# Splitting layer 0's values in three by the upper halves of float32 words, with the engines' orders laid anew

## The chip, the cores and the metric

The kernel runs on one core of one Trainium2 chip. The metric is the device time of one launch in microseconds. TensorE is called PE here, VectorE DVE, ScalarE ACT, GpSimd POOL and the DMA queue's engine SP.

## The reference, cut to what matters

Eight graphs of 1024 nodes with 128 features pass four residual layers; each layer reads relu(layernorm(x)) and adds its result to x. Layer 0 is a graph attention with 8 heads of 32 features, followed by a second attention over the joined heads (the kernel calls it layer 1). Two more single-head attentions (its layers 2 and 3) and a degree-normalised aggregation with two batch norms (its layer 4) follow. The part that the change touches is the first:

```python
h = jnp.einsum('bnf,hfd->bhnd', x, W1)
e = jax.nn.leaky_relu(f1[..., :, None] + f2[..., None, :], ALPHA)
e = jnp.where(mask[:, None, :, :], e, NEG)
att = jax.nn.softmax(e, axis=-1)
hp = jnp.einsum('bhij,bhjd->bhid', att, h)
```

A leaky relu of a sum has two branches, and in each the exponential is a product of a row factor and a column factor. So the softmax sum over a row's neighbours is two sums of column-scaled values: one over all neighbours, one over those on one side of a threshold.

## The kernel before, in words

**Work of layer 0.** For each head two sets of 33 columns (32 values and the factor itself, for the denominator) are made, one for each branch, in float32. The matrices that multiply them hold only 0 and a constant, as fp8: the adjacency, transposed (`AT`), and the adjacency under the threshold's comparison (`early.M`). To keep float32's accuracy each value is split into three bf16 parts: high, middle and low, and each product is three matmuls that add up in PSUM. `mask` (line 1203) multiplies the adjacency with all heads' second set at once, 24 matmuls of 264 columns for each of 8 row tiles; `head` (line 1220) multiplies one head's masked matrix with both sets, 96 matmuls of 66 columns for each half, 16 halves.

**The split** runs for each of two parts: part 0 (the set that `mask` needs) and part 1. `val` on DVE (lines 886 and 887) writes float32 values `Vf0`; `cut1` on ACT (line 597) copies them to bf16, high; `cut1` on DVE (line 906) takes this from the float32 values in place; `cut2` on ACT (line 603) copies the rest to bf16, middle; `cut2` on DVE (line 913) writes the low part. Semaphores `v_full`, `v_hi`, `v_rest` and `v_mid` hand over between the two engines, and `v_ready` releases PE. A part has 128 x 2112 elements. The three bf16 parts lie in `V0`, apart from `Vf0`; ACT later drains the heads' sums into `Vf0` (line 628).

**The order.** Each engine's order is written out by hand as a list of steps, read by `order` and run by `run`. A step's letter says whose it is: L is a graph in its late layers 2 to 4, A the next graph in layers 0 and 1, C the one after it, whose adjacency is converted and transposed and whose first steps of layer 0 are done ahead. An engine runs its list in order, and every dependence is a semaphore wait. Ahead of the loop C alone and A with C run, then a loop of three turns with two graphs each, then L with A, then L alone. So part 0's values, and `cut1 0`, belong to the end of the list (C), and `cut2 0` opens the next (A). `sel` compares (DVE, line 924, five tiles; ACT, line 614, three) and then masks with the adjacency (DVE, line 931). `wt` makes the late layers' weight tiles on DVE (line 943) and multiplies them on PE (line 1255); `post2` and `post3` finish a layer on DVE (from line 1001), `ln` and `lin` make the next norm, `comb1` to `comb3` join the heads (lines 966 to 988), `gcut1` and `gcut2` (lines 1024 and 1029) split layer 4's values, and `gagg` (line 1280) aggregates them. Line 1155 transposes a layer's input. `degrees` is seven small operations of DVE (lines 779 to 785). POOL broadcasts a head's row for `sel` and reduces ranges over partitions. DVE counts its own chained operations: `go` issues one, `sync` waits for all so far, `link` does both, and `CHAIN_FIRST` and `CHAIN_TURN` hold their number ahead of the loop and in one turn.

Of the kernel before, what the change touches and what calls it, by code (L numbers as in the profile page):

```python
# [65 lines left out]
L ln 2 0, A cut2 0, A sel 0, C conv 0, L ln 2 1, A mask 0, L lin 2, A mask 1, A cut1 1, L tp 2, A mask 2,
L proj 2, L rows 2, L arg 2, L mean 2, C conv 1, A cut2 1, A mask 3, A sel 1, L out1 2, A mask 4,
A mask 5, L post3 2 0, A mask 6, L post3 2 1, A mask 7, L ln 3 0, A head 0 0, L ln 3 1, A head 0 1,
A sel 2, A head 1 0, L lin 3, A head 1 1, A sel 3, L tp 3, A head 2 0, A head 2 1, A sel 4, L proj 3,
A head 3 0, L arg 3, A sel 5, L out1 3, A head 3 1, L post3 3 0, C conv 2, C conv 3, L post3 3 1,  # L70
A head 4 0, A head 4 1, A sel 6, L ln 4 0, L ln 4 1, A sel 7, A head 5 0, L lin 4, A head 5 1, C conv 4,
A head 6 0, L tp 4, C conv 5, L gproj, A head 6 1, L gcut1 0, A comb3 0, L gcut2 0, A head 7 0,
A head 7 1, L gagg 0, L gagg 1, L gagg 2, L gagg 3, A tp 1 0, L gagg 4, C conv 6, A comb3 1, L gagg 5,
A tp 1 1, L gagg 6, L gagg 7, A proj 1, C ln 0 0, L gcut1 1, L gcut2 1, C conv 7, A rows 1, A arg 1,
# [1298 lines left out]
```

## Time and profile before

| | us |
|---|---|
| median of 3 runs | 1856.38 |
| lowest and highest | 1854.93, 1861.3 |
| the profiled execution | 1856.12 |
| its span, first to last instruction | 1854.2 |
| PE busy in the span | 1531.4 (83%) |
| DVE busy | 1413.7 (76%) |
| ACT busy | 917.7 (49%) |
| mean granted TensorE clock | 0.920 of full |

The profile follows one execution. A busy share is an average over stretches with different limits, so it is read together with the waits (what an engine stood for), the chain of work that ended last, and the timeline of each engine (every instruction, merged where alike, with its start, length and the idle time ahead of it). Matmuls overlap, so their pace is a group's length divided by its count.

### The profile page before, as it was taken

To read this page: it belongs to the slowest core of one execution; us is meant where nothing else is said; L and a number is where in the kernel's file an instruction comes from. 1 tells how busy PE (TensorE), PEld (TensorE's weight loads), DVE (VectorE), ACT (ScalarE), POOL (GpSimd) and SP (SyncE) were. 2 spreads that over 40 slices of the span, in tenths; PEclk is the share of its full clock that TensorE was granted. 3 is DMA by queue.
4 is the path that set the end of the run, shared out by engine and by line. 5 is a ranking of instruction groups with operands and counts; after the bars stand their busy time and mean duration, and the time that the engine had idled before them with its cause. 6 is when DMAs were issued, how large, how long until landed. Compare 5 with 4: busy or idle time off the path is not lost.

```text
span 1854.2 us, 51868 instructions
## 1 busy us (share of the span) xinstructions
PE 1531.4 (83%) x21620; PEld 1314.8 (71%) x21620; DVE 1413.7 (76%) x2535; ACT 917.7 (49%) x1788; POOL 198.1 (11%) x171
## 2 busy tenths in 40 slices
PE   1695699897989699897989799897989799884677
PEld 1495579874987579874987579874987589864553
DVE  3587799957998589968998589957998589955324
ACT  4553645547554645647554645637554645522314
POOL 2020111021002010021002010021002011000000
PEclk9897899998999899998999899998999999997778
DMA  5001000200011100210011100200001000004003
GB/s 163 24 26 36 12 24 3 71 35 18 9 37 36 36 24 3 71 35 23 4 37 36 36 24 3 71 35 12 14 26 46 12 1 2 3 12 147 1 4 91
DMA packets 45777, 60.40 MB, mean 33 GB/s; under 512 B 4577, under 2 KB 34529, under 8 KB 45537
## 3 DMA queue, kind: packets, MB, share of 16 engines
q1 hardware_dynamic: 45536, 56.98, 10.2%
q8 instruction: 178, 2.92, 0.7%
q14 instruction: 63, 0.51, 0.1%
HBM read 45.81 MB, written 11.01 MB: 31 GB/s over the span
## 4 chain that ended last, share of the span: by engine, by line
PE 50%; DVE 30%; issue 12%; ACT 6%; DMA 1%; SPq 0%; POOL 0%; DVEq 0%; POOLq 0%; ACTq 0%
PE early_mps L1220 12%; PE late_gen L1255 8%; PE early_mps L1203 7%; PE early_mps L1255 5%; PE late_gen L1313 4%; DVE early_m L924 4%; PE early_gen L1167 4%; DVE late_ring L943 3%; DVE early_m L931 2%; PE late_gen L1291 2%; PE early_gen L1255 2%; DVE xres L1017 1%; DVE early_hn L952 1%; DVE early_vf L913 1%; PE late_gen L1155 1%
## 5 line engine op out<-in xcount | busy, mean ns | idle before, releaser
L1220 PE MATMUL early_mps<-early_vf,early_m 128*128 128x66 bf16 x12288 | 407.3, 195 | 42.2 <-ACT early_vf L628 26.3
L1220 PEld LDWEIGHTS early_mps<-early_vf,early_m 128*128 128x128 fp8e4 x12288 | 403.1, 99 | 49.7 <-issue 48.9
L1203 PE MATMUL early_mps<-early_vf,ADJ 128*128 128x264 bf16 x1536 | 203.7, 294 | 79.3 <-DVE early_vf L913 74.7
L1255 PE MATMUL late_gen<-late_hn,late_ring 128*128 128x129 f32 x2048 | 232.8, 276 | 24.0 <-DVE late_ring L943 24.0
L1255 PEld LDWEIGHTS late_gen<-late_hn,late_ring 128*128 128x128 f32 x2048 | 229.9, 192 | 27.9 <-DVE late_ring L943 18.2
L924 DVE TENSOR_SCALAR early_m<-early_fb,early_nf 128x1024 fp8e4<-128x1024 f32 x320 | 236.8, 807 | 15.7 <-issue 9.5
L1203 PEld LDWEIGHTS early_mps<-early_vf,ADJ 128*128 128x128 fp8e4 x1536 | 153.3, 101 | 124.9 <-issue 83.2
L614 ACT ACTIVATE early_m<-early_fb,early_bigf 128x1024 uint8<-128x1024 f32 x192 | 206.2, 1140 | 30.2 <-PE early_mps L1220 26.5
L943 DVE SCALAR_TENSOR_TENSOR late_ring<-late_ht,late_fac,ADJ 128x1024 f32<-128x1024 f32 x128 | 155.7, 1275 | 3.2 <-PE late_gen L1255 3.2
L931 DVE TENSOR_TENSOR early_m<-early_m,ADJ 128x1024 uint32<-128x1024 uint32 x128 | 151.8, 1228 | 2.3
L465 POOL PARTITION_BROADCAST early_fb<-early_rows x64 | 90.2, 1410 | 480.7 <-DVE early_m L931 467.8
L943 DVE SCALAR_TENSOR_TENSOR early_m<-early_fb,early_fac,ADJ 128x1024 f32<-128x1024 f32 x64 | 80.0, 1279 | 76.5 <-PE early_gen L1255 76.5
L487 POOL CAST ADJ<-ADJ 128x1024 fp8e4<-128x1024 bf16 x64 | 84.9, 1326 | 308.6 <-PE late_gen L1280 267.6
L512 ACT ACTIVATE late_un<-late_gen 128x387 f32<-128x387 f32 (+1 forms) x48 | 21.2, 457 | 184.2 <-PE late_gen L1255 184.2
L1255 PE MATMUL early_mps<-early_vf,early_m 128*128 128x129 f32 x768 | 98.6, 279 | 2.4 <-DVE early_m L943 2.4
L1313 PE MATMUL late_gen<-ADJ,late_ring 128*128 128x512 fp8e4 x384 | 97.9, 421 | 0.0
L1280 PE MATMUL late_gen<-late_ring,ADJ 128*128 128x128 bf16 x1536 | 89.6, 221 | 9.6 <-DVE late_ring L1029 9.4
L531 ACT ACTIVATE ADJ<-tps 128x1024 fp8e4<-128x1024 bf16 x64 | 65.1, 1017 | 61.8 <-PE tps L1142 60.7
L1280 PEld LDWEIGHTS late_gen<-late_ring,ADJ 128*128 128x128 fp8e4 x1536 | 87.8, 99 | 10.5 <-issue 10.4
L1255 PEld LDWEIGHTS early_mps<-early_vf,early_m 128*128 128x128 f32 x768 | 92.2, 194 | 2.6 <-issue 2.5
L512 ACT ACTIVATE late_hn<-late_gen 128x387 f32<-128x387 f32 (+2 forms) x64 | 30.8, 492 | 121.4 <-PE late_gen L1313 94.7
L628 ACT ACTIVATE early_vf<-early_mps 128x264 f32<-128x264 f32 x128 | 48.8, 384 | 83.1 <-PE early_mps L1220 83.0
(241 smaller groups left out, 2302.0 us busy)
## 6 DMA issues: line engine op xcount, KB each, us to landing
adj_in<-in_adj SPq DMA_DIRECT2D x64, 512.0 KB, 3.9
xres<-in_x SPq DMA_DIRECT2D x8, 512.0 KB, 4.5
gt_dram<-late_hn SPq DMA_DIRECT2D x7, 512.0 KB, 3.3
early_vf<-gt_dram SPq DMA_DIRECT2D x14, 256.0 KB, 4.8
x_dram<-xres SPq DMA_DIRECT2D x6, 512.0 KB, 5.5
ADJ<-x_dram SPq DMA_DIRECT2D x6, 512.0 KB, 8.0
out<-ADJ SPq DMA_DIRECT2D x12, 256.0 KB, 3.4
out<-xres SPq DMA_DIRECT2D x4, 256.0 KB, 3.7
```

Source lines behind the costliest of these rows:

```text
L465: nc.gpsimd.partition_broadcast(early.Fb[:, h % 2, :], early.rows[q:q + 1, h // 4, :])\
L487: nc.gpsimd.tensor_copy(A8[:, g.par, t, :], A16[:, t, :], saturate=False).then_inc(prep.S["a8_done"], 1)
L614: last = nc.scalar.activation(early.M[:, h % 2, t, :].bitcast(U8), early.Fb[:, h % 2, :], ACT.Relu, bias=early.bigf2[:, k:k + 1], scale=ST ...
L924: go(nc.vector.tensor_scalar(early.M[:, h % 2, t, :], early.Fb[:, h % 2, :], early.nf2[:, k:k + 1], None, ALU.is_ge, saturate=False))
L931: nc.vector.tensor_tensor(m, m, a, ALU.bitwise_and).then_inc(early.S["mplus"], 1)
L943: nc.vector.scalar_tensor_tensor(st.ring[:, n % RING, :], fb_of(layer), st.fac[:, 1, j:j + 1], AT[:, g.par, j, :].bitcast(U8), ALU.max, AL ...
L1167: last = nc.tensor.matmul(o[:, (t - t0) * width:(t - t0 + 1) * width], ch[k][:, t * P:(t + 1) * P], WX[layer][k], start=(k == 0), stop=(k ...
L1203: last = nc.tensor.matmul(early.mps[:, i % 2, 0:H * E], AT[:, g.par, j, i * P:(i + 1) * P], V0[:, j, :, q, E:2 * E], start=(j == 0 and q = ...
L1220: last = nc.tensor.matmul(early.mps[:, k % 2, i * 2 * E:(i + 1) * 2 * E], early.M[:, h % 2, j, (HT * f + i) * P:(HT * f + i + 1) * P], V0[ ...
L1255: last = nc.tensor.matmul(banks[b][:, c:c + E1], tile[:, i * P:(i + 1) * P], st.V1[:, j, :], start=(j == 0 and i == tiles[0]), stop=(j == ...
L1280: last = nc.tensor.matmul(o[:, 0:F], A8[:, g.par, j, i * P:(i + 1) * P], V3[:, j, q, :], start=(j == 0 and q == 0), stop=(j == NT - 1 and ...
L1313: last = nc.tensor.matmul(o, V3[:, j, q, :], AT[:, g.par, j, f * HALF:(f + 1) * HALF], start=(j == 0 and q == 0), stop=(j == NT - 1 and q ...
```

## The change

The float32 values get one more head slot, `VS` words instead of `VF`: head h's values lie in slot h + 1, and ACT drains head h's sums into slot h, which the values of head h - 1 no longer need. A float32 word's upper 16 bits are a bf16 number (the value cut off, not rounded). `upper` views them where they lie, with a step of two bf16 elements. High is that view of the values, middle that view of the rest, and only low is written as bf16. The rest goes to a place of its own instead of over the values. So the four ACT copies of a graph are gone, with the semaphores between the engines; DVE's `cut1` waits for itself instead (`link`), which raises the counts. Layer 1's buffers move behind the longer values. The matmuls read `V0[q]`, two of three of them with a step.

```diff
-        Vf0 = early.vf[:, 0:VF].rearrange("p (t h c) -> p t h c", t=NT, h=H)
-        V0 = early.vf[:, VF:].bitcast(BF16).rearrange("p (t h q c) -> p t h q c", t=NT, h=H, q=3)
+        def upper(ap):
+            return ap.bitcast(BF16).rearrange("p (t n two) -> p t n two", t=NT, two=2)[:, :, :, 1]
+
+        values0, rest0 = early.vf[:, 0:VS], early.vf[:, VS:VS + VF]
+        slots0 = values0.rearrange("p (t h c) -> p t h c", t=NT, h=H + 1)
+        Vf0, S0 = slots0[:, :, 1:, :], slots0[:, :, 0:H, :]
+        R0 = rest0.rearrange("p (t h c) -> p t h c", t=NT, h=H)
+        hi0 = upper(values0).rearrange("p t (h c) -> p t h c", h=H + 1)[:, :, 1:, :]
+        mid0 = upper(rest0).rearrange("p t (h c) -> p t h c", h=H)
+        low0 = early.vf[:, VS + VF:].bitcast(BF16).rearrange("p (t h c) -> p t h c", t=NT, h=H)
+        V0 = (hi0, mid0, low0)
...
-            def cut1(g, k):
-
-                wait(early, g, "v_full", k + 1)
-                nc.scalar.activation(V0[:, :, :, 0, part_of(k)], Vf0[:, :, :, part_of(k)], ACT.Copy)\
-                    .then_inc(early.S["v_hi"], 1)
-
-            def cut2(g, k):
-
-                wait(early, g, "v_rest", k + 1)
-                nc.scalar.activation(V0[:, :, :, 1, part_of(k)], Vf0[:, :, :, part_of(k)], ACT.Copy)\
-                    .then_inc(early.S["v_mid"], 1)
...
-                nc.scalar.activation(Vf0[:, HT * f:HT * (f + 1), h, :],
+                nc.scalar.activation(S0[:, HT * f:HT * (f + 1), h, :],
...
-                wait(early, g, "v_hi", k + 1)
                 c = part_of(k)
-                nc.vector.tensor_tensor(Vf0[:, :, :, c], Vf0[:, :, :, c], V0[:, :, :, 0, c], ALU.subtract)\
-                    .then_inc(early.S["v_rest"], 1)
+                link(nc.vector.tensor_tensor(R0[:, :, :, c], Vf0[:, :, :, c], hi0[:, :, :, c], ALU.subtract))
...
-                wait(early, g, "v_mid", k + 1)
                 c = part_of(k)
-                nc.vector.tensor_tensor(V0[:, :, :, 2, c], Vf0[:, :, :, c], V0[:, :, :, 1, c], ALU.subtract)\
+                nc.vector.tensor_tensor(low0[:, :, :, c], R0[:, :, :, c], mid0[:, :, :, c], ALU.subtract)\
                     .then_inc(early.S["v_ready"], 1)
...
-                                V0[:, j, h, q, :], start=(j == 0 and q == 0), stop=(j == NT - 1 and q == 2))
+                                V0[q][:, j, h, :], start=(j == 0 and q == 0), stop=(j == NT - 1 and q == 2))
```

All four orders are laid anew. DVE's, of which the end (from `A val 1` on) keeps its steps but for `C lin 0`:

```diff
-A cut2 0, L ln 2 0, L ln 2 1, A val 0 1, L lin 2, A sel 0, L rows 2, A cut1 1, L rng 2, L arg 2, L val 2,
-L wt 2 0, L wt 2 1, A cut2 1, L wt 2 2, L wt 2 3, A sel 1, L post2 2 0, L post2 2 1, L post3 2 0,
...
-L wt 3 1, L wt 3 2, L wt 3 3, A sel 5, L post2 3 0, L post2 3 1, L post3 3 0, L post3 3 1, L ln 4 0,
-L ln 4 1, A sel 6, L lin 4, A sel 7, A comb1 0, A comb2 0, L gcut1 0, A comb3 0, L gcut2 0, A comb1 1,
...
+A cut2 0, L ln 2 0, L ln 2 1, L lin 2, A sel 0, A sel 1, L rows 2, L rng 2, L arg 2, L val 2, L wt 2 0,
+L wt 2 1, L wt 2 2, L wt 2 3, A val 0 1, A cut1 1, A cut2 1, L post2 2 0, L post2 2 1, L post3 2 0,
...
+L wt 3 1, A sel 5, L wt 3 2, L wt 3 3, A sel 6, L post2 3 0, L post2 3 1, L post3 3 0, L post3 3 1,
+L ln 4 0, L ln 4 1, A comb1 0, L lin 4, A sel 7, A comb2 0, L gcut1 0, A comb3 0, L gcut2 0, A comb1 1,
```

On PE layer 3's four pairs of weight tiles move from behind `A head 3 1` to behind `A head 4 1`, `L tp 4` from ahead of `A head 6 1` to behind it, and `A mean 1` from ahead of `L gout` to behind `C tr 0`. On ACT `A sel 1` moves from behind `A mask 3` to the front beside `A sel 0`, `A sel 6` ahead of `L out1 3`, `A sel 7` stays ahead of a head drain (`A head 5 1` instead of `A head 5 0`), `C lin 0` moves ahead of `L gout`, and conversions (`C conv`) are spread otherwise. On POOL the broadcast that belongs to `A sel 1` moves ahead of layer 2's range reduction.

## Rows read from the trace of the kernel before

**Rows 1.** The page's totals: busy us (share of the span) and instructions, by engine.
```profile
PE 1531.4 (83%) x21620; PEld 1314.8 (71%) x21620; DVE 1413.7 (76%) x2535; ACT 917.7 (49%) x1788; POOL 198.1 (11%) x171
```

**Rows 2.** The chain that ended last, shares of the span by engine.
```profile
PE 50%; DVE 30%; issue 12%; ACT 6%; DMA 1%; SPq 0%; POOL 0%; DVEq 0%; POOLq 0%; ACTq 0%
```

**Rows 3.** Windows: stretch, its us, busy us (count) of PE, PEld, DVE, ACT, POOL.
```profile
857.00:1067.00 210.00, 184.86 (x2689) 161.49 (x2690) 172.13 (x308) 113.03 (x222) 25.11 (x20) 0.93 0.10 30
```

**Rows 4.** The waits: engine, line, releaser, total us, times, longest.
```profile
PE early_mps L1203 <- DVE early_vf L913: 74.7, 8, 11.4
...
DVE early_vf L906 <- ACT early_vf L597: 20.2, 9, 3.0
```

**Rows 5.** Timeline of DVE at the split: start us, length us, instruction, idle before.
```profile
845.68 2.28 DVE L887 TENSOR_TENSOR early_vf<-early_hn,early_fac 128x2048 f32<-128x2048 f32 x1
...
850.10 2.36 DVE L906 TENSOR_TENSOR early_vf<-early_vf 128x2112 f32<-128x2112 f32 x1 [2.14 <-ACT early_vf L597]
...
853.65 0.17 DVE L785 TENSOR_TENSOR rc<-rcr,rc 128x8 bf16<-128x8 f32 x1
...
854.54 2.36 DVE L913 TENSOR_TENSOR early_vf<-early_vf 128x2112 bf16<-128x2112 f32 x1 [0.72 <-ACT early_vf L603]
```

**Rows 6.** Timeline of ACT at the split.
```profile
848.05 2.02 ACT L597 ACTIVATE early_vf<-early_vf 128x2112 bf16<-128x2112 f32 x1 [0.84 <-DVEq L892]
...
852.49 2.02 ACT L603 ACTIVATE early_vf<-early_vf 128x2112 bf16<-128x2112 f32 x1 [1.15 <-DVE early_vf L906]
```

**Rows 7.** Timeline of PE in the same graph and at the next one's start.
```profile
857.05 4.49 PE L1203 MATMUL early_mps<-early_vf,ADJ 128*128 128x264 bf16 x24 [9.16 <-DVE early_vf L913]
...
875.31 3.03 PE L1203 MATMUL early_mps<-early_vf,ADJ 128*128 128x264 bf16 x24
...
915.25 3.12 PE L1220 MATMUL early_mps<-early_vf,early_m 128*128 128x66 bf16 x96 [0.67 <-DVE early_m L931]
...
933.29 14.56 PE L1255 MATMUL late_gen<-late_hn,late_ring 128*128 128x129 f32 x128 [1.45 <-DVE late_ring L943]
...
964.48 5.32 PE L1220 MATMUL early_mps<-early_vf,early_m 128*128 128x66 bf16 x96 [3.77 <-ACT early_vf L628]
...
981.72 4.18 PE L1280 MATMUL late_gen<-late_ring,ADJ 128*128 128x128 bf16 x72
...
994.37 1.09 PE L1155 MATMUL early_gen<-ident,early_hn 128*128 128x128 f32 x8 [0.89 <-DVE early_hn L988]
...
1066.99 5.26 PE L1203 MATMUL early_mps<-early_vf,ADJ 128*128 128x264 bf16 x24 [10.91 <-DVE early_vf L913]
```

**Rows 8.** Timeline of DVE, layer 3's post-processing and the last split before the aggregation.
```profile
947.96 1.15 DVE L1001 TENSOR_TENSOR late_rden<-late_un,emp 128x4 f32<-128x4 f32 x1 [0.23 <-ACT late_un L512]
...
968.14 1.25 DVE L966 TENSOR_TENSOR early_dn<-early_dn,early_vf 128x1056 f32<-128x1056 f32 x1
...
980.36 1.22 DVE L1029 TENSOR_TENSOR late_ring<-late_ring 128x1024 bf16<-128x1024 f32 x1
```

**Rows 9.** Timeline of DVE at the split after the loop's turn.
```profile
1064.39 2.36 DVE L913 TENSOR_TENSOR early_vf<-early_vf 128x2112 bf16<-128x2112 f32 x1 [2.79 <-issue]
```

**Rows 10.** The page's costliest groups: two weight loads.
```profile
L1220 PEld LDWEIGHTS early_mps<-early_vf,early_m 128*128 128x128 fp8e4 x12288 | 403.1, 99 | 49.7 <-issue 48.9
...
L1255 PEld LDWEIGHTS late_gen<-late_hn,late_ring 128*128 128x128 f32 x2048 | 229.9, 192 | 27.9 <-DVE late_ring L943 18.2
```

**Rows 11.** Timeline of DVE around layer 2's start and end.
```profile
862.98 3.40 DVE L924 TENSOR_SCALAR early_m<-early_fb,early_nf 128x1024 fp8e4<-128x1024 f32 x5
...
866.41 2.36 DVE L931 TENSOR_TENSOR early_m<-early_m,ADJ 128x1024 uint32<-128x1024 uint32 x2
...
869.78 0.16 DVE L823 TENSOR_TENSOR late_csum<-late_csum 128x1 f32<-128x1 f32 x1 [1.01 <-ACT late_ht L514]
...
873.99 0.17 DVE L840 TENSOR_REDUCE late_f2r<-late_hn 128x1 f32<-128x8 f32 x1 [1.46 <-ACT late_hn L512]
...
895.70 0.15 DVE L1001 TENSOR_TENSOR late_rden<-late_un,emp 128x4 f32<-128x4 f32 x1
```

More of the change, by code:

```diff
@@ L64 @@
+A mean 1, A wt 1 0, C tr 1, A wt 1 1, C tr 2, A wt 1 2, A wt 1 3, C tr 3, C tp 0, C tr 4, C proj 0,
+C rows 0, C tr 5, C mean 0, C tr 6, C tr 7
 """,
     act="""
[L66 to L74, printed above, removed]
@@ L75 @@
-L gstat, L gq, C ln 0 1, L gout, C tr 0, C tr 1, C lin 0, C tr 2, A mean 1, A out1 1, C tr 3, C tp 0,
-A post3 1 0, C proj 0, A post3 1 1, C tr 4, C rows 0, C arg 0, C tr 5, C tr 6, C cut1 0, C tr 7,
-C mean 0
+A sel 0, A sel 1, L ln 2 0, L ln 2 1, A mask 0, L lin 2, A mask 1, L tp 2, A mask 2, C conv 0, L proj 2,
+A mask 3, L rows 2, L arg 2, L mean 2, C conv 1, A mask 4, L out1 2, L post3 2 0, A mask 5, C conv 2,
+C conv 3, A mask 6, L post3 2 1, A mask 7, L ln 3 0, L ln 3 1, A head 0 0, A head 0 1, A sel 2,
@@ new lines @@
+A head 1 0, L lin 3, A head 1 1, A sel 3, A head 2 0, L tp 3, A head 2 1, A sel 4, L proj 3, A head 3 0,
+L arg 3, C conv 4, A head 3 1, A sel 5, A head 4 0, A sel 6, L out1 3, A head 4 1, L post3 3 0,
+A head 5 0, L post3 3 1, L ln 4 0, C conv 5, L ln 4 1, A sel 7, A head 5 1, L lin 4, L tp 4, A head 6 0,
+L gproj, A head 6 1, L gcut1 0, A comb3 0, L gcut2 0, A head 7 0, A head 7 1, C conv 6, L gagg 0,
+L gagg 1, L gagg 2, L gagg 3, L gagg 4, A tp 1 0, L gagg 5, A comb3 1, A tp 1 1, L gagg 6, L gagg 7,
@@ L86 @@
-A val 1, A wt 1 0, A wt 1 1, C lin 0, A wt 1 2, L gend, A wt 1 3, A post2 1 0, A post2 1 1, C rows 0,
+L wt 3 1, A sel 5, L wt 3 2, L wt 3 3, A sel 6, L post2 3 0, L post2 3 1, L post3 3 0, L post3 3 1,
+L ln 4 0, L ln 4 1, A comb1 0, L lin 4, A sel 7, A comb2 0, L gcut1 0, A comb3 0, L gcut2 0, A comb1 1,
+A comb2 1, A comb3 1, L greg, C ln 0 0, L gcut1 1, A rows 1, C ln 0 1, L gcut2 1, C lin 0, A rng 1,
+A arg 1, A val 1, A wt 1 0, A wt 1 1, A wt 1 2, A wt 1 3, L gend, A post2 1 0, A post2 1 1, C rows 0,
@@ L699, in _ @@
             nc.scalar.activation(WX3[:, 0:F], early.gen[:, 0, 0:F], ACT.Copy).then_inc(w_act, 1)
-            run(act, "act", dict(conv=conv, tr=tr, ln=ln, lin=lin, tp=tp, proj=proj, rows=rows, mean=mean, arg=arg, cut1=cut1,
-                          cut2=cut2, sel=sel, mask=mask, head=head, out1=out1, comb3=comb3, post3=post3,
+            run(act, "act", dict(conv=conv, tr=tr, ln=ln, lin=lin, tp=tp, proj=proj, rows=rows, mean=mean, arg=arg, sel=sel,
+                          mask=mask, head=head, out1=out1, comb3=comb3, post3=post3,
                           gproj=gproj, gcut1=gcut1, gcut2=gcut2, gagg=gagg, gstat=gstat, gq=gq, gout=gout))
@@ L1203, in mask @@
                         last = nc.tensor.matmul(early.mps[:, i % 2, 0:H * E], AT[:, g.par, j, i * P:(i + 1) * P],
[L1204 removed]
+                                                V0[q][:, j, :, E:2 * E], start=(j == 0 and q == 0),
                                                 stop=(j == NT - 1 and q == 2))
```

38 lines of the change are left out of this document (18 added, 20 removed).

## The prediction

> **What bounds the kernel now.** I read the page's totals first: TensorE (PE) is busy 83% of the span, VectorE (DVE) 76% [rows 1]. The chain that ended last runs half through PE and 30% through DVE, 6% through ScalarE (ACT) [rows 2]. So neither engine bounds the whole; they hand over to each other, and ACT matters only where it stands between them. The stretch from one graph's first layer-0 matmul to the next shows the same: of 210.0 us PE is busy in 184.9, DVE in 172.1, ACT in 113.0 [rows 3]; there are eight graphs and seven such intervals, so a microsecond won per graph is worth seven or eight in all. The waits then say where PE stands: the longest it has is in front of the eight mask stages (line 1203), for DVE's line 913, 74.7 us in 8 times, 9.3 each [rows 4]. DVE in its turn waits 20.2 us for ACT's copy at line 597 [rows 4].
>
> The timelines show that wait from inside. DVE finishes the numerator values at 845.68 + 2.28 = 847.96 [rows 5]. ACT rounds them at 848.05 to 850.07 [rows 6], DVE subtracts from 850.10 to 852.46, ACT rounds the rest from 852.49 to 854.51 [rows 6], and DVE subtracts again from 854.54 to 856.90, after `degrees` has filled the time to 853.82, 0.72 before that [rows 5]. PE starts at 857.05 after 9.16 us of standing [rows 7]. Every piece of it is on the path: 9.09 us from the values to PE.
>
> **The change, part by part.**
>
> *The split of part 0.* The two ACT copies go. DVE's two subtractions stay, with the same 2112 elements and float32 arithmetic. I take 2.36 us for each, as now: the new strided bf16 operand stands in for a contiguous one beside a float32 operand. No row shows that form. The nearest one is line 1029, a subtraction of float32 and contiguous bf16: 1.22 us for 1024 elements [rows 8], the rate of 2.36 for 2112. Nothing is faster there, so I allow no gain; as the upper bound I take twice 2.36, an operand with gaps at half that rate. New chain: 0.1 (own semaphore) + 2.36 + 0.1 + 1.4 for `degrees` (now it stands in the path instead of under ACT's copy) + 2.36 + 0.15 to PE = 6.45 us, 2.65 less than 9.09. After a turn of the loop DVE has an issue gap of 2.79 before line 913 [rows 9] in place of the 0.72; the chain is then 11.2 long and part of the gap lies under ACT's copy. In the new kernel all of it follows `degrees`: 6.45 + 2.79 = 9.25, 1.9 less. Two of the eight waits are of this kind, the longest of 11.4 [rows 4] and the 10.91 [rows 7]. **Term 1: 6 x 2.65 + 2 x 1.9 = 20 us.**
>
> *The split of part 1.* It is needed by head 0, that is by about 902.2 in this graph (head 2 starts at 915.25 after four groups of 3.1 us and a wait of 0.67 [rows 7]). It moves behind layer 2's weights and ends at 892.0 (below): the cover is PE's masks, which have ten us to go. Cost nothing; without that cover each us would hit PE.
>
> *ACT loses four copies of 2.02 us* [rows 6], 8 us per graph. It is idle for almost half of the stretch [rows 3], so that itself is worth nothing beyond the path above; drains queued behind the copies come somewhat earlier.
>
> *Memory and waits.* Head results go to the slot ahead of their own, which the previous head has left. No new wait is on that. The two links add two semaphore increments and one wait of 0.1 us per part.
>
> *The matmuls.* Two of three parts of each product now stream bf16 words that lie 4 bytes apart: 8192 of the 12288 at line 1220 and 1024 of 1536 at line 1203. Today's pace is 3.12 us / 96 = 32.5 ns for 66 columns [rows 7]. The nearest row that streams elements 4 bytes apart is the float32 product at 14.56 / 128 = 114 ns for 129 columns, 0.88 ns a column [rows 7]; at that rate 66 columns take 58 ns. So the bounds are 0 and 8192 x 25.7 ns = 211 us, plus the masks'. I take 0: a float32 product also loads its weights twice as long, 192 ns against 99 [rows 10], which points to two passes over the operand and not to the reading of it. The Trainium skill (Advanced Engine Details and Errata, section Memory Cachelines) says that SBUF reads go at full speed with at least two hits on each 16-byte line; four of these elements fall in a line, so by it the cost is 0, by the float32 row it would be 211 us. No row here shows such an operand.
>
> *The orders, DVE up to layer 2's weights.* A second comparison (sel 1, 3.40 + 2.36 = 5.8 us [rows 11]) comes ahead of layer 2's weights; the values and first subtraction of part 1 (2.4 + 2.36) go behind. Between 856.90 and 869.78 less 1.01 idle [rows 11] are 11.9 us of work; new 854.25 + 11.9 - 2.4 + 5.8 + some 0.6 for the rstd that the values had covered = 870.1, rows done by 870.6. The range reduction, which today waits 1.46 us for ACT until 873.99 [rows 11], follows PE and ACT, which are 2.65 earlier: 871.3. So DVE is just in time, and layer 2's matmuls start 2.65 earlier; the work that was pulled ahead fills idle time. From 873.99 to the post-processing at 895.70 are 21.7 us [rows 11]; less the second subtraction and sel 1 (8.1) 13.6 remain, and 7.1 for part 1's three steps come behind: the post-processing starts at 871.3 + 13.6 + 7.1 = 892.0, 3.7 earlier. PE's wait of 0.67 before head 2 [rows 7] goes too.
>
> *The orders behind it.* On PE layer 3's eight weight tiles move behind heads 4 (two groups of 3.1 us), on DVE sel 6 moves ahead of layer 3's post-processing and comb1 0 ahead of lin 4. Carried on by hand: PE begins layer 3's tiles near 935.4 (today 933.29 [rows 7]) and ends near 950.0; from there DVE has what it does today between 947.96 and 981.58 [rows 8], 33.6 us, less sel 6 with 5.8: it reaches 977.8 or, with a few waits of a tenth, 978.1, and the aggregation of layer 4 starts 3.6 earlier than 981.72 [rows 7]. The 3.77 us for ACT's drain at 964.48 [rows 7] shrinks to about 3, not away, since ACT's sel 7 now stands ahead of that drain. From the aggregation to the end of layer 1 nothing is shortened: comb1 1 follows at once, the transposes at 994.37 [rows 7] come as much earlier, and PE is full up to the last layer-1 tile. So a graph gains between 2.65 and 3.6. The extra 0.95 hangs on a dozen hand-laid steps; I take half, 0.45, in the seven graphs with other layers beside them. **Term 2: 3 us.**
>
> Sum against the profiled execution: 1856.1 - 20 - 3 = **1833 us**. That execution is 0.3 us below the median shown, so nothing shifts.
>
> **The rivals.**
>
> *The order gives it back (slower).* Layer 3 ends behind two more head groups (6.2 us), and lin 4 behind comb1 0 (four operations of 1.25 [rows 8], 5.0), while only sel 6 (5.8) was taken out of their way. If layer 4's chain (lin, transpose, projection, split) rather than DVE's total sets its aggregation, it starts 6.2 + 5.0 - 5.8 = 5.4 later against the masks, 2.8 a graph beyond what the split won: 7 x 2.8 = 19, 1875 us. It decides where the aggregation starts more than 127.3 us after mask 0 (981.72 - 857.05 = 124.7 today). For it: ACT's lin 4 ends hard before the transposes today. Against: DVE's own work up to gcut2 ends later than that chain in my layout.
>
> *No change.* The mask wait falls by 2.65 but the same sits at layer 4's aggregation: 1851 to 1861.
>
> *The strided operand streams at the float32 row's rate.* 211 us at the heads and 1024 x 264 x (0.88 - 0.48) ns = 108 at the masks: about 2170 us. Against it the paragraph above.
>
> *More than forecast.* All 0.95 arrives, and PE's first 24 mask matmuls, which take 4.49 us after the standing [rows 7] where later ones take 3.03 [rows 7], keep the faster pace: 20 + 7 x 0.95 + 8 x 1.46 = 38, 1818 us.
>
> **How the numbers follow.** Forecast and the case above it share 0.80 (0.68 and 0.12); no change 0.08; order slower 0.07; strided operand 0.05. About 0.3%, 5.6 us, is what a measurement tells apart from no change. The range runs from 1820, short of the full upper case, to 1855, which takes in half of the no-change case and a subtraction that costs up to 1 us more each; out are about 0.17 above and 0.03 below.
>
> **What would show it.** Right: the wait before line 1203 near 6.5 us (8.5 to 9 after a turn), total about 55; DVE's subtractions at 2.36; head groups at 3.1 us per 96; layer 2's post-processing 3 us earlier after the masks' old start; aggregation 123.5 to 125.5 us after mask 0; mask 0 to mask 0 some 3 us shorter. Wrong: head matmuls over 35 ns; subtractions over 3 us; a mask wait that is short while waits at the layer-3, layer-4 transposes or aggregation grow by the same.

## The result, and the profile after

The changed kernel takes 1844.78 us, the median of five runs (1840.16 to 1846.06), beside 1858.6 us (1854.93 to 1864.4) for the kernel before. The ratio is 0.9918, with an interval from 0.9903 to 0.9934: 15.2 us faster, where 23 were forecast, and inside the forecast's range of 1820 to 1855. The profiled execution took 1845.32.

The page of the kernel after: its totals (busy time, share of the span, instructions), the shares of the chain that ended last, and the group of the masks:

```profile
PE 1544.6 (84%) x21620; PEld 1317.4 (71%) x21620; DVE 1425.9 (77%) x2535; ACT 855.7 (46%) x1756; POOL 205.5 (11%) x171
...
PE 54%; DVE 29%; issue 11%; ACT 4%; DMA 1%; SPq 0%; POOL 0%; DVEq 0%; POOLq 0%; ACTq 0%
...
L1197 PE MATMUL early_mps<-early_vf,ADJ 128*128 128x264 bf16 x1536 | 213.2, 301 | 70.8 <-DVE early_vf L907 66.0
```

ACT has lost its copies: 917.7 us busy [rows 1] are now 855.7. But PE and DVE, on which the time hangs [rows 2], are both busier than before with exactly as many instructions, 21620 and 2535: DVE by 12.2 us (1413.7 [rows 1] to 1425.9), PE by 13.2. So instructions became longer, and the totals alone already say so.

The wait for the split (engine, tile and line waited for; us in total, times, longest):

```profile
PE early_mps L1197 <- DVE early_vf L907: 66.0, 8, 10.7
```

It was 74.7 [rows 4] and should have been about 55. PE's timeline over one interval (start, length, operation; in brackets the idle time ahead):

```profile
848.30 4.88 PE L1197 MATMUL early_mps<-early_vf,ADJ 128*128 128x264 bf16 x24 [7.80 <-DVE early_vf L907]
...
867.43 3.19 PE L1197 MATMUL early_mps<-early_vf,ADJ 128*128 128x264 bf16 x24
...
906.52 3.12 PE L1214 MATMUL early_mps<-early_vf,early_m 128*128 128x66 bf16 x96 [0.30 <-DVE early_m L925]
...
928.96 14.54 PE L1249 MATMUL late_gen<-late_hn,late_ring 128*128 128x129 f32 x128
...
956.23 5.44 PE L1214 MATMUL early_mps<-early_vf,early_m 128*128 128x66 bf16 x96 [3.80 <-ACT early_vf L626]
...
972.43 4.18 PE L1274 MATMUL late_gen<-late_ring,ADJ 128*128 128x128 bf16 x72 [0.83 <-DVE late_ring L1023]
```

Against [rows 7]: the stop before the mask is 7.80 (9.16 before), a group of 24 later mask matmuls takes 3.19 (3.03 before), a head group still 3.12, and the aggregation starts 972.43 - 848.30 = 124.13 after mask 0 (124.67 before).

DVE's timeline of the same turn tells where the 12 us come from:

```profile
834.95 1.03 DVE L873 TENSOR_SCALAR early_args<-early_args 128x64 f32<-128x64 f32 x1
...
836.22 1.54 DVE L1010 SCALAR_TENSOR_TENSOR early_vf<-early_vf 128x512 f32<-128x512 f32 x1 [0.24 <-DVE early_args L873]
837.79 1.53 DVE L1011 TENSOR_TENSOR xres<-xres,early_vf 128x512 f32<-128x512 f32 x1
...
839.56 2.28 DVE L885 TENSOR_TENSOR early_vf<-early_hn,early_fac 128x2048 f32<-128x2048 f32 x1
841.88 2.36 DVE L902 TENSOR_TENSOR early_vf<-early_vf 128x2112 f32<-128x2112 f32 x1
...
845.80 2.35 DVE L907 TENSOR_TENSOR early_vf<-early_vf 128x2112 bf16<-128x2112 f32 x1
...
886.43 0.15 DVE L995 TENSOR_TENSOR late_rden<-late_un,emp 128x4 f32<-128x4 f32 x1
```

The same three small operations in the kernel before:

```profile
843.60 0.19 DVE L875 TENSOR_SCALAR early_args<-early_args 128x64 f32<-128x64 f32 x1
...
844.03 0.69 DVE L1016 SCALAR_TENSOR_TENSOR early_vf<-early_vf 128x512 f32<-128x512 f32 x1 [0.24 <-DVE early_args L875]
844.75 0.69 DVE L1017 TENSOR_TENSOR xres<-xres,early_vf 128x512 f32<-128x512 f32 x1
```

The split itself is what was forecast: both subtractions 2.36 with the strided operand, and from the end of the values at 841.84 to PE at 848.30 are 6.46 us, forecast 6.45. What the forecast did not have lies just ahead: 0.19, 0.69, 0.69 became 1.03, 1.54, 1.53, together 2.53 us. POOL's timelines say what ran beside them: a cast beside each of the first two, the second broadcast beside the third. After:

```profile
833.34 1.29 POOL L475 PARTITION_BROADCAST early_fb<-early_rows  x1 [0.97 <-ACT early_rows L522]
834.88 1.06 POOL L497 CAST ADJ<-ADJ 128x1024 fp8e4<-128x1024 bf16 x1 [0.25 <-POOL early_fb L475]
836.18 1.04 POOL L497 CAST ADJ<-ADJ 128x1024 fp8e4<-128x1024 bf16 x1 [0.24 <-POOL ADJ L497]
837.45 1.47 POOL L475 PARTITION_BROADCAST early_fb<-early_rows  x1 [0.23 <-POOL ADJ L497]
```

Before, POOL had one broadcast there, and the next was held behind `L rng 2` until long after the split:

```profile
841.99 1.29 POOL L465 PARTITION_BROADCAST early_fb<-early_rows  x1 [0.97 <-ACT early_rows L512]
...
874.94 1.32 POOL L465 PARTITION_BROADCAST early_fb<-early_rows  x1 [0.23 <-POOL late_f2g L473]
```

The change's POOL list puts `C a8 6, C a8 7` behind `C rng 0`, whose range reduction ends with head 0's broadcast, and `A sel 0, A sel 1`, which broadcast heads 1 and 2, ahead of `L rng 2`. Two casts and a broadcast now run in the very stretch in which DVE alone decides. The Trainium skill (SBUF — State Buffer, section SBUF: two separate sides) says that DVE and GpSimd share one pair of SBUF ports as an exclusive lock: a DVE operation with two SBUF inputs and a GpSimd operation that reads SBUF exclude each other, the later one blocking fully. By that rule the trace agrees in kind for lines 1010 and 1011, which began behind them with two inputs each: 0.85 longer beside a cast of 1.04 us, 0.84 longer beside a broadcast of 1.47. What was left of the cast and the broadcast by then was 1.00 and 1.13 us, so a full block is not shown to the tenth.

**A table by stage.** From the timelines of PE and DVE I took, for the six intervals from graph 2's mask 0 to graph 8's, the means of: mask 0 to the first operation of layer 1's post-processing (line 995); from there to the end of the values (line 885); from there to the next mask 0. All kernels of the study stand in it; ratios are to the kernel before, measured anew beside each. A kernel's stages are those of its one profiled execution.

| kernel | mask to post | post to values | values to mask | interval | median us | ratio (interval) |
|---|---|---|---|---|---|---|
| before | 181.9 | 16.8 | 9.8 | 208.5 | 1858.6 | 1 |
| after | 179.2 | 19.3 | 7.4 | 205.9 | 1844.78 | 0.9918 (0.9903 to 0.9934) |
| split_only | 182.8 | 16.75 | 7.45 | 207.0 | 1849.05 | 0.9945 (0.993 to 0.9961) |
| split_packed | 181.9 | 16.8 | 7.4 | 206.1 | 1836.15 | 0.9888 (0.9868 to 0.9908) |
| orders_only | 189.1 | 19.3 | 9.8 | 218.2 | 1924.9 | 1.0363 (1.0348 to 1.0378) |
| orders_only_b | 183.5 | 19.3 | 9.8 | 212.6 | 1892.34 | 1.02 (1.0178 to 1.0222) |
| casts_ahead | 180.0 | 17.75 | 7.4 | 205.2 | 1838.07 | 0.9885 (0.9867 to 0.9902) |
| extra_cast | 179.0 | 20.0 | 7.4 | 206.4 | 1842.21 | 0.9935 (0.9912 to 0.9957) |
| quiet_chain | 179.6 | 16.8 | 7.4 | 203.8 | 1822.54 | 0.9821 (0.9802 to 0.9839) |
| quiet_same_act | 180.9 | 16.8 | 7.4 | 205.1 | 1834.75 | 0.987 (0.9849 to 0.9891) |
| hold_both | 184.1 | 15.8 | 7.6 | 207.5 | 1853.42 | 0.9972 (0.9961 to 0.9983) |
| packed_thrice | 178.95 | 19.3 | 7.4 | 205.65 | 1840.13 | 0.9904 (0.9891 to 0.9918) |
| strided_thrice | 180.3 | 19.3 | 7.4 | 207.0 | 1847.2 | 0.9958 (0.9942 to 0.9974) |

So the result is made of three numbers per graph, not one: 2.4 won at the split, 2.7 won between the mask and the post-processing, 2.5 lost on DVE ahead of the values.

**The end of the span.** With six intervals 2.6 shorter, graph 8's mask 0 comes 17.5 us earlier (1483.90 to 1466.44), but the span ends only 11.0 earlier. From that mask to the end were 370.3 us and are 376.8. The windows view shows it (window, length, then busy time and count of PE, weight loads, DVE, ACT and POOL, the granted clock, DMA share and GB/s). The kernel after; the first two rows are used further down:

```profile
990.30:998.80 8.50, 8.50 (x106) 6.59 (x105) 6.63 (x29) 3.78 (x8) 0.00 (x0) 1.00 0.00 0
998.80:1027.30 28.50, 28.50 (x215) 21.50 (x212) 15.37 (x15) 10.47 (x26) 8.38 (x6) 0.94 0.17 57
...
1670.90:1687.20 16.30, 16.17 (x128) 16.01 (x128) 8.58 (x7) 0.94 (x2) 0.00 (x0) 0.90 0.53 130
...
1466.40:1843.20 376.80, 297.04 (x3379) 241.09 (x3379) 232.39 (x444) 127.06 (x266) 13.42 (x14) 0.84 0.11 32
```

The kernel before, the same group of 128 matmuls and the same stretch:

```profile
1687.60:1702.30 14.70, 14.53 (x128) 14.37 (x128) 8.39 (x7) 0.99 (x3) 0.00 (x0) 1.00 0.62 152
...
1483.90:1854.20 370.30, 287.57 (x3379) 236.60 (x3379) 232.21 (x444) 134.37 (x272) 14.33 (x15) 0.87 0.11 33
```

The same 3379 matmuls keep PE busy 9.5 us longer, at a mean granted clock of 0.84 in place of 0.87; the group of 128 takes 16.17 at 0.90 and 14.53 at 1.00. So part of what was won up to there was given back at a lower clock. No run changed that stretch alone, and it does not follow the change either: in the kernels of the table it took from 369.8 us (split_packed) to 379.9 (hold_both), and 370.7 in extra_cast and 370.3 in strided_thrice, which have the changed orders.

### The profile page after: what moved, and what is told of

It reads as the page before. It is cut to its first block, busy times and chain, and to the rows that moved or that the text cites. A ratio compares the mean times of both kernels' runs of the same rounds, so it can differ in the third digit from the quotient of the medians.

```text
span 1843.2 us, 51839 instructions
## 1 busy us (share of the span) xinstructions
PE 1544.6 (84%) x21620; PEld 1317.4 (71%) x21620; DVE 1425.9 (77%) x2535; ACT 855.7 (46%) x1756; POOL 205.5 (11%) x171
## 4 chain that ended last, share of the span: by engine, by line
PE 54%; DVE 29%; issue 11%; ACT 4%; DMA 1%; SPq 0%; POOL 0%; DVEq 0%; POOLq 0%; ACTq 0%
PE early_mps L1197 10%; PE early_mps L1214 10%; PE late_gen L1249 7%; PE early_mps L1249 5%; DVE early_m L918 5%; PE late_gen L1307 5%; PE early_gen L1161 4%; DVE late_ring L937 3%; DVE early_m L925 2%; PE late_gen L1285 2%; PE late_gen L1161 2%; PE early_gen L1249 2%; DVE xres L1011 2%; PE late_gen L1274 1%; DVE early_hn L946 1%
## 5 line engine op out<-in xcount | busy, mean ns | idle before, releaser
L1197 PE MATMUL early_mps<-early_vf,ADJ 128*128 128x264 bf16 x1536 | 213.2, 301 | 70.8 <-DVE early_vf L907 66.0
L918 DVE TENSOR_SCALAR early_m<-early_fb,early_nf 128x1024 fp8e4<-128x1024 f32 x320 | 244.2, 828 | 28.8 <-PE early_mps L1214 26.7
L475 POOL PARTITION_BROADCAST early_fb<-early_rows x64 | 101.0, 1579 | 595.5 <-DVE early_m L925 581.7
L937 DVE SCALAR_TENSOR_TENSOR late_ring<-late_ht,late_fac,ADJ 128x1024 f32<-128x1024 f32 x128 | 162.2, 1325 | 5.3 <-PE late_gen L1249 4.6
L937 DVE SCALAR_TENSOR_TENSOR early_m<-early_fb,early_fac,ADJ 128x1024 f32<-128x1024 f32 x64 | 95.4, 1522 | 45.4 <-PE early_gen L1249 45.4
L1274 PE MATMUL late_gen<-late_ring,ADJ 128*128 128x128 bf16 x1536 | 89.7, 221 | 12.1 <-DVE late_ring L1023 12.1
L1136 PE MATMUL tps<-identb,ADJ 128*128 128x128 bf16 x512 | 44.6, 237 | 56.2 <-ACT ADJ L541 37.3
L1136 PEld LDWEIGHTS tps<-identb,ADJ 128*128 128x128 bf16 x512 | 36.1, 106 | 70.3 <-issue 43.3
```

The source lines that it names most:

```text
L475: nc.gpsimd.partition_broadcast(early.Fb[:, h % 2, :], early.rows[q:q + 1, h // 4, :])\
L918: go(nc.vector.tensor_scalar(early.M[:, h % 2, t, :], early.Fb[:, h % 2, :], early.nf2[:, k:k + 1], None, ALU.is_ge, saturate=False))
L937: nc.vector.scalar_tensor_tensor(st.ring[:, n % RING, :], fb_of(layer), st.fac[:, 1, j:j + 1], AT[:, g.par, j, :].bitcast(U8), ALU.max, AL ...
L1197: last = nc.tensor.matmul(early.mps[:, i % 2, 0:H * E], AT[:, g.par, j, i * P:(i + 1) * P], V0[q][:, j, :, E:2 * E], start=(j == 0 and q = ...
L1274: last = nc.tensor.matmul(o[:, 0:F], A8[:, g.par, j, i * P:(i + 1) * P], V3[:, j, q, :], start=(j == 0 and q == 0), stop=(j == NT - 1 and ...
```

## The experiments

**The split alone, with the old orders.** The lists of before, less ACT's four copies.

```diff
 act:
-L ln 2 0, A cut2 0, A sel 0, ... A mask 1, A cut1 1, L tp 2, ... A cut2 1, A mask 3, ... C cut1 0, C tr 7
+L ln 2 0, A sel 0, ... A mask 1, L tp 2, ... A mask 3, ... C tr 7
```

> The new split with the old orders. Theory (the wait before the masks is cut by the split, but POOL's work takes it back in the changed kernel): the time from the values to the first mask matmul is 6.4 us against 9.1, DVE's stretch from layer 1's post-processing to the values stays at 16.8 us, and the masks with strided operands cost 1.3 us a graph more; net 1.4 less in eight graphs, 11 us under the kernel before. The prediction's own sum, in which the split gives 20 us, says 20 under it. If strided operands slow DVE, the stretch of 16.8 grows here too.

It gains 10 us (0.55%), not 20. The third column fell as forecast, 9.8 to 7.45, and PE's wait before the masks is near the forecast's 55; the second is untouched. What came back stands in the first, 0.9 more, and in the last stretch, 379.1 us against 370.3. Waits and mask matmuls of split_only:

```profile
PE early_mps L1198 <- DVE early_vf L908: 54.6, 8, 9.3
```

```profile
870.94 3.19 PE L1198 MATMUL early_mps<-early_vf,ADJ 128*128 128x264 bf16 x24
```

**The orders alone.** The kernel before with the new lists, where ACT's copies had to be put somewhere: part 0's first, part 1's between `L out1 2` and `L post3 2 0`.

```diff
 act:
-L ln 2 0, A cut2 0, A sel 0, C conv 0, ...
+A cut2 0, A sel 0, A sel 1, L ln 2 0, ... A mask 4, L out1 2, A cut1 1, A cut2 1, L post3 2 0, A mask 5, ...
 dve:
-... A val 0 1, L lin 2, A sel 0, L rows 2, A cut1 1, ... A cut2 1, L wt 2 2, L wt 2 3, A sel 1, L post2 2 0
+... L lin 2, A sel 0, A sel 1, L rows 2, ... L wt 2 3, A val 0 1, A cut1 1, A cut2 1, L post2 2 0
```

> The new orders with the old split, ACT's copies set into them. Theory (orders gain 3.7 us a graph between the first mask and layer 1's post-processing, and lose 2.5 in the stretch from there to the values): 8 us under the kernel before. The prediction's term 2 says 3 us under. If the lost 2.5 us come from the new split's operands, the stretch is 16.8 us here and the gain is 25 us.

67 us slower. DVE waits for ACT's rounding of part 1, 63.5 us in all, and ACT's copies in their turn hold up its drain of the masks, for which PE stops. Waits, then PE:

```profile
DVE early_vf L905 <- ACT early_vf L596: 63.5, 16, 5.9
```

```profile
940.19 5.44 PE L1202 MATMUL early_mps<-early_vf,ADJ 128*128 128x264 bf16 x24 [7.30 <-ACT early_dn L621]
```

So the new orders can't be had with a part 1 that goes back and forth between the engines at this place. This says nothing yet about them where it doesn't, but the second column does: 19.3 here too, without any new split.

**The orders alone, part 1 at its old place.**

```diff
 act:
-... A mask 1, L tp 2, ... C conv 1, A mask 4, L out1 2, A cut1 1, A cut2 1, L post3 2 0
+... A mask 1, A cut1 1, L tp 2, ... C conv 1, A cut2 1, A mask 4, L out1 2, L post3 2 0
 dve:
-... L wt 2 3, A val 0 1, A cut1 1, A cut2 1, L post2 2 0
+... L ln 2 1, A val 0 1, L lin 2, A sel 0, A sel 1, L rows 2, A cut1 1, L rng 2, ... L wt 2 1, A cut2 1, L wt 2 2, ...
```

> The new orders with the old split once more, but with part 1's values, subtractions and copies at their old places ahead of and among layer 2's weights, so that ACT's copies hold back no mask drain. Theory: no wait of 7 us in the masks, first mask to layer 1's post-processing some 3 us shorter than the kernel before (the orders' gain, which needs no new split), then 19.3 and 9.1 (11.2 at the turn): about 1.2 less a graph, 8 us under the kernel before. Rival (the orders pay only with part 1 split late, which needs the split without ACT): first mask to post-processing no shorter than before, 10 to 15 us over the kernel before.

Still 37 us slower. With part 1 and sel 1 both ahead of layer 2's weights, PE gets them 25.75 us after mask 0 (22.78 before) and stands 3.27 for them in this turn:

```profile
898.69 15.99 PE L1254 MATMUL late_gen<-late_hn,late_ring 128*128 128x129 f32 x128 [3.27 <-DVE late_ring L942]
```

In these two placements the orders win nothing without the new split: the two parts of the change are not a sum of two terms. With the split they are worth about 5 us (0.9918 beside split_only's 0.9945, intervals that overlap a little), and 23 once POOL is out of the way (0.9821, below).

**POOL's two casts back ahead of the arguments.**

```diff
 pool:
-C a8 2, C a8 3, C a8 4, C a8 5, A sel 7, C rng 0, C a8 6, C a8 7
+C a8 2, C a8 3, C a8 4, C a8 5, C a8 6, C a8 7, A sel 7, C rng 0
```

> The changed kernel, but POOL's last two casts of the adjacency stand again ahead of the next graph's range reduction, as before. Theory (the DVE operations beside these casts take longer): of 19.3 us from layer 1's post-processing to the values 1.7 go, 13 us under the changed kernel; the broadcast behind them moves up and still costs DVE 0.8 us. Rival (DVE's slow operations have to do with ACT or with the new layout): 19.3 us and the time stay.

The second column falls from 19.3 to 17.75, about 6 us in the time (ratios 0.9918 and 0.9885, whose intervals are just apart). That is the sign and the place, but half of the size. The broadcast that had followed the casts came earlier in their place and fell beside line 873, which took 1.29 us instead of 1.03. DVE, then POOL, of casts_ahead:

```profile
834.51 1.29 DVE L873 TENSOR_SCALAR early_args<-early_args 128x64 f32<-128x64 f32 x1
```

```profile
834.41 1.34 POOL L475 PARTITION_BROADCAST early_fb<-early_rows  x1 [0.22 <-POOL early_fb L475]
```

**One cast more.** For the last tile the same cast runs twice, and its readers wait for nine.

```diff
+                if t == NT - 1:
+                    alone()
+                    nc.gpsimd.tensor_copy(A8[:, g.par, t, :], A16[:, t, :], saturate=False).then_inc(prep.S["a8_done"], 1)
+                    wait(prep, g, "a8_done", NT + 1)
```

> The changed kernel with POOL's last cast done twice, in the same place. Theory (each cast or broadcast of POOL beside DVE's path costs it 0.85 us): the stretch from layer 1's post-processing to the values grows from 19.3 to 20.2, 7 us over the changed kernel, 1852. Rival (POOL has no part in it): 19.3 and the same time.

The stretch grows by 0.7 (19.3 to 20.0), and in the timeline a fourth operation is touched, the copy at line 888:

```profile
841.51 1.03 DVE L877 TENSOR_SCALAR early_args<-early_args 128x64 f32<-128x64 f32 x1
...
845.87 1.12 DVE L888 COPY early_vf<-early_fac 128x64 f32<-128x64 f32 x1
```

In the time the two kernels can't be told apart (0.9935, 0.9912 to 0.9957, beside 0.9918), where 7 us were expected; that POOL's cast lengthens the stretch rests on the timeline alone.

**POOL quiet beside the chain.** Head 1's broadcast (in `A sel 0`) waits for the split of part 0, the casts go behind it, and ACT's `A sel 1`, which needs it, goes later.

```diff
+                if h == 1:
+                    wait(early, g, "v_ready", 1)
 pool:
-A sel 0, A sel 1, L rng 2, ... C a8 5, A sel 7, C rng 0, C a8 6, C a8 7
+A sel 0, A a8 6, A a8 7, A sel 1, L rng 2, ... C a8 5, A sel 7, C rng 0
 act:
-A sel 0, A sel 1, L ln 2 0, L ln 2 1, A mask 0, L lin 2, A mask 1, L tp 2, ...
+A sel 0, L ln 2 0, L ln 2 1, A mask 0, L lin 2, A mask 1, A sel 1, L tp 2, ...
```

> The changed kernel with POOL kept quiet beside DVE's path from layer 1's end to the masks: the second broadcast waits for the low parts of part 0, the last two casts come behind it, and ACT's second comparison moves behind its second mask drain. Theory (all of the longer stretch is POOL's): from layer 1's post-processing to the values 16.8 us instead of 19.3, 6.4 from there, and the gain arrives in time: 2.5 a graph, 16 us under the changed kernel, 1829. Rival, from the run with casts ahead (1.4 won in the stretch, but only 0.9 a graph in time): a part comes back between the masks and layer 2, 10 us under it. If the stretch stays above 18, the theory falls.

DVE, then POOL's held broadcast, then the wait of quiet_chain:

```profile
825.74 1.21 DVE L871 TENSOR_TENSOR early_sarg<-early_hn,early_cb 128x64 f32<-128x64 f32 x1
...
827.33 0.19 DVE L875 TENSOR_SCALAR early_args<-early_args 128x64 f32<-128x64 f32 x1
...
827.76 0.69 DVE L1012 SCALAR_TENSOR_TENSOR early_vf<-early_vf 128x512 f32<-128x512 f32 x1 [0.24 <-DVE early_args L875]
828.48 0.69 DVE L1013 TENSOR_TENSOR xres<-xres,early_vf 128x512 f32<-128x512 f32 x1
```

```profile
838.20 1.30 POOL L477 PARTITION_BROADCAST early_fb<-early_rows  x1 [11.19 <-DVE early_vf L909]
```

```profile
PE early_mps L1199 <- DVE early_vf L909: 55.0, 8, 9.3
```

The operations are back at 0.19, 0.69 and 0.69, the second column at 16.8, the mask wait at the forecast's 55, and the time at 1822.54: 0.9821, by the ratios 33 us below the kernel before and 18 below the changed one. It beats both. Seven times the 2.5 that left the stretch are 17.5.

**The same, with ACT's list left as the change has it.**

> The kernel with POOL quiet, but ACT's order as in the changed kernel: ACT's second comparison waits for the held broadcast ahead of layer 2's norm. Theory (POOL alone made the difference): the stretch is 16.8 us and from the broadcast's end at about 1.4 us after the first mask ACT needs 3.2 us for the comparison, so layer 2's norm is about 2 us late and half of the gain is lost: 1830. Rival (ACT's order was what helped in the quiet kernel): 1840 or more. If the lateness is hidden: 1823.

Half of the gain goes, 1834.75 us. ACT's second selection now stands ahead of layer 2's layer norm and waits for the held broadcast, and DVE waits behind it:

```profile
848.15 0.17 DVE L808 TENSOR_TENSOR late_newton<-late_rstd 128x8 f32<-128x8 f32 x1 [2.41 <-ACT late_rstd L553]
```

A held broadcast has readers on ACT, and they have to move with it.

**Both broadcasts held.** As quiet_chain, with `h <= 1` in the new wait, and on DVE `A sel 0` ahead of `L lin 2`.

> As the quiet kernel, with head 0's broadcast held as well, and DVE's first comparison ahead of layer 2's norm step. Theory (each POOL operation beside DVE's path costs it about 0.9 us): the operation of 1.2 us at the arguments falls to 0.2 and the stretch from 16.9 to 15.9; if the comparison that now starts later stays hidden, 8 us under the quiet kernel, 1815. Rival: ACT's first comparison starts 1.4 us after the first mask instead of long before and pushes layer 2's norm back by 2 us: the time is that of the quiet kernel or up to 8 over it.

28 us slower than quiet_chain by the ratios (1853.42). The stretch itself gains one more: 15.8, since line 871 no longer runs beside the first broadcast. DVE, then ACT:

```profile
837.57 0.23 DVE L871 TENSOR_TENSOR early_sarg<-early_hn,early_cb 128x64 f32<-128x64 f32 x1
...
867.36 2.36 DVE L927 TENSOR_TENSOR early_m<-early_m,ADJ 128x1024 uint32<-128x1024 uint32 x2 [3.27 <-ACT early_m L614]
```

```profile
850.47 3.23 ACT L614 ACTIVATE early_m<-early_fb,early_bigf 128x1024 uint8<-128x1024 f32 x3 [5.38 <-POOL early_fb L477]
...
860.67 3.19 ACT L559 ACTIVATE late_un<-xres,late_nmr,late_rstd 128x128 f32<-128x128 f32 x8 [6.31 <-DVE late_nmr L813]
```

But ACT's first selection now starts after 5.38 us of waiting, DVE after it, and layer 2's weights reach PE 27.0 us after mask 0 instead of 22.5. One us won ahead of the mask cost 4.5 behind it, where the rival had allowed at most 8 us in all.

**The strided operand, three of three parts and none.** In the new kernel all three matmuls of a product read one part; both leave out the three-part sum, so the accuracy but no instruction.

```diff
-        V0 = (hi0, mid0, low0)
+        V0 = (low0, low0, low0)
```

These are packed_thrice's lines; strided_thrice has `(hi0, hi0, hi0)`. The packed kernel also takes `low0` as a sum of rest and high, so that it is written by the same kind of operation.

> The changed kernel with all three matmuls of a product reading the packed low part (it holds the rest plus the high part; the three-part sum is left out, so the output is another). Theory (bf16 elements 4 bytes apart cost the mask matmuls 5%, the head matmuls nothing): 24 mask matmuls take 3.03 us again instead of 3.19, 1.3 us a graph, 10 us under the changed kernel; heads stay at 3.12 for 96. Rival (the masks' pace is due to PE's clock): both stay.

> The changed kernel with all three matmuls of a product reading the high part, whose elements lie 4 bytes apart (the three-part sum is left out). Theory: a strided mask matmul takes 12 ns more than a packed one (3.19 against 3.00 for 24, of which 16 are strided), so 24 take 3.29, and the time is 0.8 us a graph, 6 us over the changed kernel; heads stay near 3.1 for 96. Rival (the step costs nothing beyond the first): as the changed kernel.

A later group of 24 mask matmuls and a group of 96 head matmuls, packed and then strided:

```profile
864.96 3.00 PE L1197 MATMUL early_mps<-early_vf,ADJ 128*128 128x264 bf16 x24
...
903.35 3.04 PE L1214 MATMUL early_mps<-early_vf,early_m 128*128 128x66 bf16 x96 [0.42 <-DVE early_m L925]
```

```profile
871.50 3.29 PE L1197 MATMUL early_mps<-early_vf,ADJ 128*128 128x264 bf16 x24
...
911.04 3.20 PE L1214 MATMUL early_mps<-early_vf,early_m 128*128 128x66 bf16 x96 [0.18 <-DVE early_m L925]
```

3.00, 3.19 and 3.29 for none, 16 and 24 strided of 24: 0.19 / 16 = 12 ns each, 264 columns in 8 runs of 33. The head matmuls, 66 columns, follow in small: 3.04, 3.12 and 3.20 us for none, 64 and 96 strided of 96. The step is not all that tells these kernels apart, though. The kernel before has no strided operand either and takes 3.03 and 3.12 [rows 7]; packed_thrice reads one part three times, laid out otherwise. Against the kernel before, the masks pay 0.16 / 16 = 10 ns for each strided matmul and the heads nothing. Of 1024 strided mask matmuls that is 10 to 12 us in all, or 1.3 to 1.5 per graph.

strided_thrice is 7.4 us slower than the changed kernel by the ratios, with intervals just apart. Yet packed_thrice is only 2.6 us faster, and there the intervals overlap. The first column is 0.25 shorter, not 1.5. Up to the aggregation it is 0.95 shorter on the mean (124.1 to 123.2); 0.75 came back in the stage from the output product to layer 1's last weight tile. The windows of the kernel after for it stand above, from 990.30 to 1027.30. The same two stages of packed_thrice:

```profile
987.00:995.60 8.60, 8.60 (x106) 6.69 (x105) 6.66 (x29) 3.87 (x8) 0.00 (x0) 0.92 0.00 0
995.60:1025.10 29.50, 29.50 (x215) 21.79 (x213) 15.36 (x14) 10.43 (x26) 8.38 (x6) 0.91 0.16 55
```

The same instructions, PE busy throughout in both: 37.0 us at a granted clock of 1.00 and 0.94, 38.1 at 0.92 and 0.91. Why the clock was lower there no run shows.

**The split alone, packed.** split_only with the packed edit, so it also leaves out the three-part sum.

> The new split with the old orders, all three matmuls reading the packed low part (the three-part sum is left out). It shows what the split is worth without the stride: the prediction's term 1 says 20 us under the kernel before; the run with the split alone gave 10, and first mask to layer 1's post-processing had grown by about 1.1 us a graph there. Theory: that 1.1 goes, 9 us under the split alone, 19 under the kernel before. Rival (the growth came from the clock or another wait): 10 under the kernel before.

1836.15 us: 20.8 less than the kernel before (0.0112 x 1858.74; the interval allows 17 to 25), and 10.6 less than split_only by the ratios. With no strided operand left, the time shows term 1 at its forecast size, and the first column is that of the kernel before, 181.9. The 10.6 are not the masks' price alone: the edit also takes the heads from 3.12 to 3.04 us per 96, and of the 16.1 us between the two profiled spans 9.3 lie in the last stretch (379.1 against 369.8). Its mask group:

```profile
865.04 3.00 PE L1198 MATMUL early_mps<-early_vf,ADJ 128*128 128x264 bf16 x24
```

## Why the prediction came out as it did, step by step

- **Term 1, the split of part 0: 2.65 a graph and 1.9 at a turn, 20 us.** Held, in each piece: subtractions of 2.36, 6.46 us from values to mask (6.45 forecast), and 9.3 to 9.5 at a turn (9.25 forecast). Alone it took 20.1 us from PE's wait before the masks (74.7 to 54.6, split_only); alone and packed it measured 20.8 us in the time.
- **DVE up to the values: taken as it was.** This is the step that failed. The forecast followed the moved steps of PE, ACT and DVE, but never asked what POOL's moved steps run beside, so that it put their cost at nothing without a reason. Two casts and a broadcast came to lie beside three operations of DVE in the one stretch where DVE decides, and made it 16.8 to 19.3, 2.5 a graph or 17 us in the seven intervals. Taking them out gave 18 us back (quiet_chain); moving two of the three gave 6, adding one made the stretch longer. It is why the mask wait is 66.0 in total and not 55.
- **Masks' stride: taken as 0.** Mis-sized, if far nearer to 0 than to the float32 row's rate: 10 to 12 ns for each of 1024. Taking the step out of masks and heads together gave 10.6 us with the old orders and 2.6, not clear of noise, in the new kernel. For the heads 0 was right against the kernel before. The Trainium skill's rule (Advanced Engine Details and Errata, section Memory Cachelines), full speed with at least two hits on a line, agrees with the heads of the two kernels (3.12 both times) and not with the masks (3.19 beside 3.03); the measurement decides.
- **Term 2, the orders: 0.45 a graph, at most 0.95.** Mis-sized. In the six intervals mask to post-processing fell by 2.7 in spite of the strided masks; against split_only, which has them too, by 3.6 (182.8 to 179.2). Layer 2's post-processing starts 44.6 after the values instead of 47.7, 3.1 earlier (3.7 forecast); layer 3's tiles start 80.7 after mask 0 (81.0 forecast); the aggregation 124.13 (123.5 to 125.5 forecast). Up to there the hand-laid steps held, and PE's wait for the late layers' weight tiles fell from 24.0 us in all to 4.7 (22.7 in split_only). "From the aggregation to the end of layer 1 nothing is shortened" did not: on the mean 0.9 went between the aggregation and layer 1's broadcasts (18.7 to 17.8) and 0.65 behind that. Two of before's six intervals had 20.0 and 20.3 there at a granted clock of 0.91 and 0.92, the other four 17.8 to 18.3 at 1.00; the kernel after has 17.7 to 17.9 in all. In one of the two PE is busy for 18.14 us (the line below), where the kernel after has 16.5 to 16.6. So a part of the 2.7 is clock, and how much the orders brought it about was not separated. The forecast gave the gain to seven graphs: in the first interval the stage grew by 2.6 (131.6 to 134.2), and in graph 8 it stayed (177.9 and 178.0).
- **ACT's drain at the heads: 3.77, to shrink to about 3.** It stayed, at 3.80.
- **The rivals.** "The order gives it back" asked for an aggregation later than 127.3 after mask 0; it starts at 124.13. PE's wait there grew by only 2.7 us in all (9.4 to 12.1), which excludes "no change", and the heads at 3.12 exclude the float32 rate. "More than forecast" had its first half (the orders gave even more), and not its second: the first 24 masks take 4.88, not less.
- **The sum.** In the profiled executions 20 come from the split, 17 go back to POOL, and the orders bring 2.7 x 6 = 16 less the 2.6 of the first interval and about 1 more ahead of the first mask. That makes the 17.5 us by which graph 8's mask comes earlier. The last stretch took 6.5 back (370.3 to 376.8), which leaves the 11.0 between the two spans; the ratio of all executions says 15. The forecast of 23 was 8 too high. That it lies so near is in part luck: the cost of POOL, put at nothing, and the gain of the orders, put at 3, were both wrong by more than 10 us and nearly cancel.

The kernel before, one interval from the aggregation to layer 1's broadcasts:

```profile
1193.10:1213.40 20.30, 18.14 (x244) 17.73 (x242) 17.92 (x40) 8.56 (x23) 6.94 (x5) 0.92 0.09 24
```

## What to carry to other kernels

When an order is laid anew, go through GpSimd's list for what it runs beside, not only for whether it is in time: a step that looks free because its engine is 11% busy can cost wherever VectorE alone is on the path. Hold such steps until the chain has passed, and move their readers along with them, or the readers' queue pays more than the chain won (1834.75 and 1853.42 beside 1822.54). And test an order together with the change that it was made for: here the new lists alone cost 37 to 67 us, and with the split they won 5 to 23.
